# Two-layer transformer megakernel: a step's maxima go out in three transfers instead of six, and layer 0 works five units into the second next step instead of two

**Profile.** One profiled execution on the slowest core, in us unless ns is written; L12 is line 12 of the kernel. 1 busy time (PEld: TensorE's weight loads), 2 busy tenths in 40 slices (PEclk: granted clock), 3 DMA queues, 4 the chain that ended last, 5 costly groups with the idle time before them and its releaser, 6 DMA issues. The chain is left out here.

```text
span 2597.5 us, 54227 instructions
## 1 busy us (share of the span) xinstructions
PE 1835.0 (71%) x17852; PEld 1308.4 (50%) x17853; DVE 1558.0 (60%) x2850; ACT 1102.0 (42%) x2152; POOL 516.7 (20%) x462
## 2 busy tenths in 40 slices
PE   5993767775577999999119779989886240399940
PEld 2772444454466999998115333433335230277740
DVE  3653554447445666666449589889865874155556
ACT  2651443344354444444015347767783532133310
POOL 0441000001480000000546600000000236300036
PEclk8996888785567999999659879999998555699975
DMA  4333333202372111111523422222201016222244
GB/s 131 113 117 120 123 110 103 76 16 82 128 239 85 48 48 46 47 48 41 158 84 130 157 81 80 82 85 69 73 10 43 23 44 208 97 83 81 83 156 149
DMA packets 197091, 240.13 MB, mean 92 GB/s; under 512 B 27764, under 2 KB 156436, under 8 KB 196420
## 3 DMA queue, kind: packets, MB, share of 16 engines
q1 hardware_dynamic: 178852, 183.93, 22.4%
q0 software_dynamic: 17696, 54.02, 6.1%
q10 hardware_dynamic: 384, 0.05, 0.0%
HBM read 133.10 MB, written 103.84 MB: 91 GB/s over the span
## 5 line engine op out<-in xcount | busy, mean ns | idle before, releaser
L829 DVE TENSOR_REDUCE a_mx<-a_pmx 128x4 f32<-128x512 f32 (+1 forms) x448 | 458.2, 1057 | 174.7 <-PE a_pmx L780 149.2
L877 ACT ACTIVATE a_probs<-a_pst 128x512 f32<-128x512 f32 (+2 forms) x832 | 421.6, 561 | 292.3 <-PE a_pst L796 256.0
L1799 PE MATMUL m_ph<-m_zh,m_w 128*128 128x256 f16 x2808 | 322.7, 274 | 18.5 <-DVE m_zh L1877 18.3
L1813 PE MATMUL m_py<-m_w,m_zh 128*128 x2808 | 319.3, 273 | 0.1
L1799 PEld LDWEIGHTS m_ph<-m_zh,m_w 128*128 x2808 | 272.9, 98 | 59.9 <-issue 25.8
L1813 PEld LDWEIGHTS m_py<-m_w,m_zh 128*128 128x128 f16 x2808 | 268.3, 98 | 35.4 <-issue 2.0
L1936 POOL DMA_INDIRECT m_got<-m_ys_d,m_slot x128 | 126.1, 985 | 769.9 <-issue 769.3
L809 PE MATMUL a_pacc<-a_probs,a_V 128*32 128x256 f32 (+4 forms) x3456 | 254.6, 378 | 0.7 <-ACT a_probs L877 0.3
L790 PE MATMUL a_pst<-a_Qs,a_Ks 51*128 51x192 f16 (+4 forms) x1280 | 164.2, 314 | 102.3 <-DMA a_Qs<-a_nmp 70.3
L1883 DVE CAST m_zh<-x_res 128x512 f16<-128x512 f32 x234 | 99.5, 425 | 207.4 <-ACT x_res L1849 103.9
L1847 ACT ACTIVATE x_res<-m_ph,m_b,m_s 128x256 f32<-128x256 f32 x312 | 157.2, 561 | 126.3 <-PE m_ph L1799 117.1
(11 more groups left out here) (207 smaller groups left out, 2991.0 us busy)
## 6 DMA issues: line engine op xcount, KB each, us to landing
xs_d<-a_zero POOLq DMA_DIRECT2D x26, 768.0 KB, 4.9
m_zh<-xs_d SPq DMA_DIRECT2D x78, 256.0 KB, 2.7
m_ys_d<-x_res SPq DMA_DIRECT2D x78, 256.0 KB, 2.1
v_d<-p_vt SPq DMA_DIRECT2D x16, 1024.0 KB, 4.6
parts_d<-p_part SPq DMA_DIRECT2D x64, 256.0 KB, 2.6
a_V<-v_d SPq DMA_DIRECT2D x32, 512.0 KB, 3.9
a_Qs<-parts_d SPq DMA_DIRECT2D x192, 64.0 KB, 2.7
a_Ks<-parts_d SPq DMA_DIRECT2D x192, 64.0 KB, 2.4
```

The lines of the kernel that those rows point to most:

```text
L829: nc.vector.tensor_reduce(mx[:, part, :, ps[0]:ps[0] + len(ps), i], src, AX.X, ALU.max).then_inc(m_done, 1)
L877: nc.scalar.activation(probs[:, (hg * NV + g) % NGB, 2 * a + u % 2, 0:w], pst[:, bank(hg, u), 0:w], ACT.Exp, scale=HD ** -0.5).then_inc(ex ...
L1799: mm = nc.tensor.matmul(ph[:, (G * par + g) % 4, q * ROWS:(q + 1) * ROWS], self.w1[:, bass.ds(e, 1), c, wp, m * P:(m + 1) * P].rearrange(" ...
L1813: mm = nc.tensor.matmul(py[:, a, 0:D], hh[:, par, m, hp, a * P:(a + 1) * P], self.w2[:, bass.ds(e, 1), m, wp, :].rearrange("p a n -> p (a ...
```

**Starting point.**

- median of 3 runs: 2609.05 us (2609.0 to 2611.69)
- the profiled execution's own time: 2599.41 us
- its span: 2597.5 us
- PE busy: 1835.0 us (71%)
- DVE busy: 1558.0 us (60%)
- ACT busy: 1102.0 us (42%)
- POOL busy: 516.7 us (20%)
- attention of layer 0, step 0 to its end: 240.2 to 547 us of the span
- attention of layer 1, step 0 to its end: 1521.9 to 1957 us of the span

**Computes.**

```
scores = jnp.einsum('bhqd,bhkd->bhqk', q, k) * scale
scores = jnp.where(allowed[None, None], scores, -jnp.inf)   # layer 0: last 64 keys; layer 1: causal
attn = jax.nn.softmax(scores, axis=-1)
out = jnp.einsum('bhqk,bhkd->bhqd', attn, v)
```

**Modification.** Three edits. In layer 0 `M0` becomes 5; layer 1 keeps its value. `send_max` issues three transfers rather than six: one per half-precision part, whose destination takes in both row groups of `Qs` (partitions 48+c and 112+c) at once. PE's wait counts three transfers.

```
-            M0 = NM * 3 // 10
+            M0 = NM * 3 // 10 if layer else 5
...
                 for c in range(3):
-                    for r in range(2):
-                        eng.dma_start(Qs[par][ROW2 * r + KROWS + c:ROW2 * r + KROWS + c + 1, :, :].rearrange("a p (i q) -> a (p i) q", q=P),
-                                      nmp[2 * TPB * r:2 * TPB * (r + 1), c, :]).then_inc(max_in[par], 16)
+                    eng.dma_start(Qs[par][KROWS + c:KROWS + c + ROW2 + 1:ROW2, :, :].rearrange("r p (i q) -> r (p i) q", q=P), nmp[:, c, :]).then_inc(max_in[par], 16)
...
-                            pe.wait_ge(max_in[hg], 96 * b + 96)
+                            pe.wait_ge(max_in[hg], 48 * b + 48)
```

**Estimate beforehand.** PE's waits for the maxima in layer 0 (66.9 us), with half clock behind them, were taken as the bound; 87.3 us in layer 0 and 2.3 in layer 1 turn 2609.05 into 2519.5 us, range 2503 to 2552.

**Outcome.** New time over old: 0.9616, so faster.

The changed kernel takes 2509.76 us (median of 4 runs, 2505.8 to 2516.69), beside 2610.37 us for the kernel before (4 runs, 2609.0 to 2613.14). The ratio is 0.9616, with an interval of 0.9592 to 0.964: faster by 3.8%. The forecast of 2519.5 us lies 9.7 us above the median, and its range holds it. The profiled execution took 2505.8 us (span 2503.7), against 2599.4 before: 93.6 us less, where the prediction summed 89.6. By the medians the gain is 100.6 us.

What follows compares the result with a forecast made beforehand.

Steps and rivals of the forecast that it cites:

- Steps 1 to 12: Layer 0: from 231.8 us to 165.8 us, at 13.3 us a step plus one exception at step 8; gain 66.0 us.
- the jump: Layer 0, step 8: PE's return to its loop head leaves 4.6 us, with 1.6 us of half clock behind.
- PE's own step: Layer 0: PE's own work in a step at full clock throughout, 13.0 us.
- SP's chain: Layer 0: loads, sending and landing take 12.8 us step to step; rival of a longer chain, 2540 us, chance 0.2.
- the half us set aside for scatter: Layer 0: chains of 12.8 and 13.0 us leave a little wait by scatter, so a step was taken as 13.3 us.
- My 0.4 us for two DMA engines: New transfers of maxima: if only two engines share each, landing comes 0.4 us later, after 2.1 us.
- The clock: Layer 0, steps 1 to 12: from 0.84 to above 0.95; rival that it stays low, 2540 us, chance 0.07.
- Step 0, steps 13 and 14, step 15: Layer 0's other steps: gains of 4.2 us (wait gone), 15.5 us (PE sets the length) and 1.6 us (full clock).
- Layer 0 together: Sum of all layer 0 gains: 4.2 + 66.0 + 15.5 + 1.6 = 87.3 us.
- Layer 1: Plan kept; only ACT's six issues ahead of its first step are on the path, a gain of 2.3 us.

Runs made afterwards that it cites:

- three_only: Changed kernel with layer 0's M0 line put back, so three transfers but nmT in its old place: 2561.53 us, ratio 0.9809.
- send_mid: Changed kernel with SP's sending of the maxima put between the loads of Qs and Ks and the load of V: 2506.93 us, ratio 0.9612.
- fill: Kernel before, with 13 junk matmuls of 512 columns ahead of PE's wait for maxima in steps 1 to 14 of layer 0: 2583.97 us, ratio 0.9913.
- m0_only: Kernel before with only layer 0's M0 set to 5, the six transfers kept: 2541.32 us, ratio 0.9734.
- m0_4: Changed kernel with M0 of 4 in place of 5 in layer 0, so nmT stands one unit later: 2511.45 us, ratio 0.9626.
- send_first: Changed kernel with the sending of step s+1 ahead of the loads of step s+3 in SP's list: 2542.04 us, ratio 0.9738.
- mid_unroll_all: Kernel with the sending between the loads, plus loops over sequences written out on PE, DVE, ACT and SP, against the kernel before: 2490.71 us, ratio 0.9553.
- unroll_pe: Changed kernel with PE's loop over sequences written out in both attention layers: 2502.87 us, ratio 0.958.

**Why the prediction was right.**

**Steps 1 to 12** gained 70.4 us, forecast 66.0. Without the jump (3.04) and the half clock behind it (step 8 is 13.79 us long, a step without a wait, from 361.69 to 374.36, 12.67) they take 13.1 us each, where I had 13.3. **PE's own step** was 13.0 in the sum and is 12.7.

**SP's chain**, 12.8 us in the sum, is 13.3 us in step 2: 1.26 to the first load (265.63 to 266.89), 7.94 of loads, 0.04, 1.1 to the start of the third issue and 3.0 of landing. The issues were over-priced by 0.1 and the landing under-priced by 0.9 in this step; at the seven starts where PE waits for maxima the landing is 2.5 to 3.0 us. It is luck that the half us set aside for scatter covered this. My 0.4 us for two DMA engines was for the wrong thing, and a later landing was not certain from their number: with nothing in front, the new transfer lands in the old one's 1.7 us (three_only). Later by 0.8 to 1.3 us it is where V's load stands ahead of it. With V's load behind the maxima the waits are gone (send_mid). That also lets them leave half a us sooner, but this alone does not do it: at the two starts shown there, a landing of 2.5 us or more would have held PE for some 0.6 us. The loads of Qs and Ks stand in front in both kernels.

**How many engines.** SP's queue (q1) moved 178852 packets before and moves 176152 now; q10 carries ACT's sends:

```profile
q1 hardware_dynamic: 176152, 183.92, 23.5%
q10 hardware_dynamic: 204, 0.05, 0.0%
```

The 180 old transfers of SP had 32 packets each, 5760 together. That leaves 5760 - 2700 = 3060 for the 90 new ones, 34 each: 32 pieces and 2 more, where the old had 16 pieces and 16 more. ACT's queue gives the same at once: 384 packets for its 12 issues before, 32 each, and 204 for 6 now, 34 each. The rule of the Trainium skill (DMA: Bandwidth & Descriptors, Why a DMA increments its semaphore by 16 and not by 1), by which this transfer would run on 2 engines, agrees with that count. It costs no time that these runs show: the landing with nothing in front stays at 1.7 us.

**The clock.** It came back to 0.99. That the wait cost a second time, 1.6 us a step, is shown by fill.

**Step 0, steps 13 and 14, step 15** gained 4.65, 16.1 and 1.4 us, forecast 4.2, 15.5 and 1.6. Layer 0 together gained 92.6 us where I had 87.3; of the difference 4.4 us are in steps 1 to 12.

**The jump** at step 8 stayed as I said, with 3.0 us and 1.1 of half clock, and not 4.6 and 1.6.

**Layer 1.** ACT's sends ahead of the first step shrank as forecast:

```profile
1423.66 2.15 ACTq L690 DMA_DIRECT2D a_Qs<-a_nmp  x3
1427.67 0.62 PE L788 MATMUL a_pst<-a_Qs,a_Ks 51*128 51x512 f16 x2
```

4.79 us have become 2.15, and PE's wait of 2.34 us is gone. But from its first `nmT` to its last, layer 1 took 403.0 us, and 410.96 before: a gain of 8, not 2.3. Most of the rest is in the two stretches from one `nmT` to the next in which steps 8 and 12 begin, at the edges of the loops (ACT's loop runs on to step 15, so that ACT jumps at step 12 too): 34.1 and 30.4 us before, 32.2 and 27.5 after. The gain repeats. The three kernels with six transfers (before, m0_only, fill) take 410.2 to 411.0 us, and the three with three transfers and SP's list in its old order (the change, three_only, m0_4) 401.9 to 403.0. With that order moved, some of it is lost: 404.5 us in send_first, 407.7 in send_mid. With all loops written out it is 395.8, and the two stretches are 26.3 like the others. The clock goes with it: step 12 takes 27.5 us at a clock of 1.00 in the change, 30.4 at 0.94 before, and 30.5 at 0.89 in send_mid. So this term of the sum was too small by some 6 us, and what it missed lies mostly at the loop edges; why the clock falls there in one kernel and not in another stays open.

The stages between and behind the layers are 8.1 us longer than in the profile of before, and the start to step 0 is 1.3 us shorter; the diff touches neither, and repeated runs of one kernel spread by as much (the four of the change by 10.9 us). So the whole came out within 4 us of the 89.6 forecast partly because these 8.1 us stand against what both layers gained beyond it.

**A size that the sum did not ask for, but my expectations did:** the share of each edit. I had left 14 us for the transfers, by their issue time alone. By themselves they gain 50 us, the place of `nmT` by itself 70, and both 101: less than the 120 of the parts, since both shorten the same wait (66.9 us in layer 0 become 34.2, 24.4 and 4.0). Too small were the step, which six issues lengthen by 1.9 us on average (15.3 against 13.4) and not by 1.5, and layer 1, with 7.2 us and not 2.3; the 2.9 us of the steps behind had been left out.

**What to carry to other kernels.**

A wait that recurs every step can cost twice: its length, and the half clock behind it, which the busy time of the same instructions shows. When the late thing is moved earlier, look for the queue that it then stands in; here SP's loads. A send put ahead of them (send_first) delays the loads, and cost 32 us more than one that stands behind them. When a wait goes, list what it covered, here PE's jump at its loop's head: writing out PE's loop took some 4 us off the two layers, and writing out those of four engines 16 us off the kernel (mid_unroll_all beside send_mid).

**What the runs showed of the hardware.**

- A wait of 2.1 us at the start of a step was followed by a clock of 0.50 (three_only, 274.60 to 276.60); behind one of 0.95 us the clock stayed at 1.00 (m0_only, 284.38 to 288.4). The length of the wait alone does not tell: of two waits of 1.04 us in unroll_pe, the one before 333.56 was followed by a step at 1.00, the one before 347.54 by 0.57 (349.5 to 353.5). The fall shows only after PE goes on (0.91 in 272.64 to 274.60), and its length differed between steps with equal waits (PE busy 12.90 and 14.27 us for the same work).
- A transfer of 32 pieces over what the packet count says are two engines was issued in 0.5 us, and landed in 1.7 us with no load ahead of it, as one of 16 pieces and 16 more packets did. Its issue is no dearer behind the loads, as the changed kernel's row of issue times in ns (min/median/max) shows:

```profile
L690 SPq DMA_DIRECT2D a_Qs<-a_nmp x90: 501/507/566, 247.4 to 1827.6; - x90
```

The issue of the old form is no dearer there either: its median is 589 ns in the kernel before, with SP idle ahead of it, and in m0_only, where those of layer 0 stand behind the loads. Single ones take up to 1.9 us in both.

- PE's jump back to the head of its loop costs 2.7 to 4.6 us in the kernels here (layer 1 of m0_only and of the kernel before), and none when the loop is written out.
